# Front of an attention kernel: first chain in halves, second queries behind head 0's rotation, four table copies in one instruction

### Which function is being tuned?

```python
xn = layernorm(x)                                  # x: (8, 512, 128)
s = complex_attention(xn, Wq, Wk, Wv, Wo)          # one head over 512 tokens, "main"
# relative-position attention and top-4 mixture of experts:
z = layernorm(xn) * ln1_g + ln1_b
q, k, v = (z @ wq), (z @ wk), (z @ wv)             # 16 heads of 8
p = sinusoid(positions) @ wp
ac = einsum('bihd,bjhd->bhij', q, k)
bd = einsum('bihd,phd->bhip', q, p)[..., i - j + S - 1]
att = softmax((ac + bd) / sqrt(8))
src = xn + einsum('bhij,bjhd->bihd', att, v) @ wo
x2 = layernorm(src) * ln2_g + ln2_b
gate = top4(sigmoid(x2 @ sel_w))                   # 32 experts
ffn = src + sum_e gate_e * (relu(x2 @ keys_e) @ values_e)
out = x + s * silu(ffn)
```

### What was edited?

The first four token tiles are transposed in two halves into two PSUM banks, with the weight products of quad 0 and of quad 1 behind one half each; the eviction to `xfT`, the matmul, the eviction and the combination of quad 0's queries are made per half of 256 tokens. Quad 1's queries go from the first chain into the front steps, behind `turn(0)`. The four copies of `k_b` (twice) and of `k_a` (once) become one instruction with a broadcast source. The weights of `wq_first` come first in their pack, which is loaded by two DMAs instead of one.

```diff
-    "front": [("wk", P), ("wq_first", 2 * P)],
+    "front": [("wq_first", 2 * P), ("wk", P)],
...
+        query_halves = (ps_guard[:, 0, 0:2 * P], ps_score[:, 0, 0:2 * P])
...
-            for name, src in (("first", first_in), ("front", front_in), ("back", back_in)):
-                eng.dma_start(packs[name], src).then_inc(s[f"{name}_in"], 16)
+            eng.dma_start(packs["first"], first_in).then_inc(s["first_in"], 16)
+            eng.dma_start(packs["front"][:, 0:P], front_in[:, 0:P]).then_inc(s["query_in"], 16)
+            eng.dma_start(packs["front"][:, P:3 * P], front_in[:, P:3 * P]).then_inc(s["front_in"], 16)
+            eng.dma_start(packs["back"], back_in).then_inc(s["back_in"], 16)
...
+            def quad_weights(q):
+                o, at = (acc, ps_score[:, 0, :])[q // 2], q % 2 * 2 * P
+                if q == 2:
+                    wait("back_in", 16)
+                    wait("turn_q_done", 1)
+                mm(o[:, at:at + 2 * P], wp4[q], span2, start=q % 2 == 0, stop=False,
+                   skip_group_check=True)
+                i = mm(o[:, at + RF:at + D], ident, own, start=False, stop=q % 2 == 1, skip_group_check=True)
+                if q % 2:
+                    i.then_inc(s["w_ps"], 1)
...
-            for t in range(T):
-                wait("zn_ready", t + 1)
-                i = tr(ps_turn[:, 0, t * P:(t + 1) * P], zn[:, t, :], ident)
-            i.then_inc(s["zT_ps"], 1)
-            wait("turn_in", 16)
-            turn_weights(0)
+            for half in range(2):
+                for t in range(2):
+                    wait("zn_ready", 2 * half + t + 1)
+                    i = tr(ps_turn[:, half, t * P:(t + 1) * P], zn[:, 2 * half + t, :], ident)
+                i.then_inc(s["zT_ps"], 1)
+                if half == 0:
+                    wait("turn_in", 16)
+                quad_weights(half)
+            wait("query_in", 16)
+            for half in range(2):
+                wait("xfT_ready", half + 1)
+                mm(query_halves[half], wq4[0], xfT[:, 2 * half * P:(2 * half + 2) * P], start=True, stop=True)\
+                    .then_inc(s["q_ps"], 1)
             wait("front_in", 16)
-            wait("xfT_ready", 1)
-            query(0)
             mm(ps_score[:, 1, :], wk, xfT[:, :], start=True, stop=True).then_inc(s["k_ps"], 1)
-            query(1)
...
             for n in front_steps:
                 ready(n - LEAD)
+                if n == -FIRST:
+                    query(1)
...
-            turn_queries(0)
+            for half, tokens in enumerate((late_tokens, early_tokens)):
+                wait("q_signed_done", half + 1)
+                i = eng.scalar_tensor_tensor(turn_q[:, 0, tokens], query_halves[half], q_low, q_signed[:, 0, tokens].bitcast(F32),
+                                             ALU.mult, ALU.subtract)
+            i.then_inc(s["turn_q_done"], 1)
...
-                for g in slots:
-                    i = eng.activation(k_b[:, g, :], part("k_b"), ACT.Copy)
-                i.then_inc(s["kb_copied"], 1)
+                eng.activation(k_b[:, slots.start:slots.stop, :], part("k_b").unsqueeze(1).to_broadcast([P, len(slots), S]), ACT.Copy)\
+                    .then_inc(s["kb_copied"], 1)
...
-            eng.activation(xfT[:, :], ps_turn[:, 0, :], ACT.Identity, bias=norms[:, 1:2], scale=norms[:, 0:1])\
-                .then_inc(s["xfT_ready"], 1)
+            for half, tokens in enumerate((late_tokens, early_tokens)):
+                wait("zT_ps", half + 1)
+                eng.activation(xfT[:, tokens], ps_turn[:, half, 0:2 * P], ACT.Identity, bias=norms[:, 1:2], scale=norms[:, 0:1])\
+                    .then_inc(s["xfT_ready"], 1)
             turn_weights(0)
-            query(0)
+            for half, tokens in enumerate((late_tokens, early_tokens)):
+                wait("q_ps", half + 1)
+                eng.activation(q_signed[:, 0, tokens], query_halves[half], ACT.Copy, scale=q_sign)\
+                    .then_inc(s["q_signed_done"], 1)
...
-                        for g in range(QH, 2 * QH):
-                            i = eng.activation(k_a[:, g, :], part("k_a"), ACT.Copy)
-                        i.then_inc(s["ka_copied_a"], 1)
+                        eng.activation(k_a[:, QH:2 * QH, :], part("k_a").unsqueeze(1).to_broadcast([P, QH, S]), ACT.Copy)\
+                            .then_inc(s["ka_copied_a"], 1)
```

More of the change, by code:

```diff
@@ L264, in build @@
                  "score_ps exp_done pv_done oT_done oTT_ps rhead_done attn_done "
-                 "chunk_hi chunk_lo chunk_hi_v chunk_lo_v pick_done xn_rstd bias_done main_hi_done main_lo_done mg_ps "
+                 "chunk_hi chunk_lo chunk_hi_v chunk_lo_v pick_done bias_done main_hi_done main_lo_done mg_ps "
                  "mmax_done mrow_done mmaxT_ps mmaxT_done mainrow_in mscore_ps "
@@ L268, in build @@
                  "attnT_ps attnT_ready wo_ps src2_done bvar brstd z2_ready z2T_ps x2T_ready x2_hi_done "
-                 "x2_lo_done logit_ps esel_done dve_chain gate_ready gateT_ps first_sent gateT_done hid_ps "
+                 "x2_lo_done logit_ps esel_done dve_chain gate_ready gateT_ps first_sent query_in gateT_done hid_ps "
                  "relu_done gsel_ps stored_gated fused_gated hid_hi_done hid_lo_done held_hi_done held_lo_done "
@@ L622, in _ @@
             mm, tr, wait = eng.matmul, eng.transpose, lambda name, n: eng.wait_ge(s[name], n)
+            def quad_weights(q):
[8 more added lines that the diff above has]
+                    i.then_inc(s["w_ps"], 1)
             def turn_weights(n):
-                o = (acc, ps_score[:, 0, :])[n]
-                if n == 1:
-                    wait("back_in", 16)
                 for q in range(2 * n, 2 * n + 2):
[L630 to L634, removed]
+                    quad_weights(q)
             def query(q):
@@ L1079, in turn_queries @@
             def turn_queries(q):
-                wait("q_signed_done", q + 1)
+                wait("q_signed_done", q + 2)
                 eng.scalar_tensor_tensor(turn_q[:, q, :], query_bank[q], q_low, q_signed[:, q, :].bitcast(F32),
@@ L1326, in query @@
             def query(q):
-                wait("q_ps", q + 1)
+                wait("q_ps", q + 2)
                 eng.activation(q_signed[:, q, :], query_bank[q], ACT.Copy, scale=q_sign).then_inc(s["q_signed_done"], 1)
             wait("first_in", 16)
-            wait("zT_ps", 1)
-            eng.activation(xfT[:, :], ps_turn[:, 0, :], ACT.Identity, bias=norms[:, 1:2], scale=norms[:, 0:1])\
-                .then_inc(s["xfT_ready"], 1)
+            for half, tokens in enumerate((late_tokens, early_tokens)):
+                wait("zT_ps", half + 1)
+                eng.activation(xfT[:, tokens], ps_turn[:, half, 0:2 * P], ACT.Identity, bias=norms[:, 1:2], scale=norms[:, 0:1])\
+                    .then_inc(s["xfT_ready"], 1)
             turn_weights(0)
-            query(0)
+            for half, tokens in enumerate((late_tokens, early_tokens)):
+                wait("q_ps", half + 1)
+                eng.activation(q_signed[:, 0, tokens], query_halves[half], ACT.Copy, scale=q_sign)\
+                    .then_inc(s["q_signed_done"], 1)
             wait("k_ps", 1)
@@ L1518, in _ @@
             wait("var_ready", 2)
-            eng.tensor_tensor(rstd[:, 0, :], var[:, 0, :], minus_half[:, 0, :], ALU.pow).then_inc(s["xn_rstd"], 1)
+            eng.tensor_tensor(rstd[:, 0, :], var[:, 0, :], minus_half[:, 0, :], ALU.pow).then_inc(s["rstd_ready"], 1)
             def add(h):
@@ L1554, in ready @@
                         low(QH * r + h)
-            wait("xn_rstd", 1)
+            wait("rstd_ready", 2)
             for t in range(T):
```

### Where does the old version spend its time?

One profiled execution on the slowest core, in us unless ns is written; L12 is line 12 of the kernel. 1 busy time (PEld: TensorE's weight loads), 2 busy tenths in 40 slices (PEclk: granted clock), 3 DMA queues, 4 the chain that ended last, 5 costly groups with the idle time before them and its releaser, 6 DMA issues.

```text
span 162.8 us, 2449 instructions; the slowest of 8 cores (161.8 to 162.8 us)
## 1 busy us (share of the span) xinstructions
PE 155.4 (95%) x773; PEld 107.0 (66%) x773; DVE 119.2 (73%) x239; ACT 102.7 (63%) x197; POOL 101.1 (62%) x90
## 2 busy tenths in 40 slices
PE   5899999999999999999999999999999999999980
PEld 2266775766474756567464735888777888888970
DVE  3538999999596987969682884548679955699154
ACT  3067897998468795778584963636866661486021
POOL 5495778499778675699940330061069999997021
PEclk9999999999999999999999999999999999999998
DMA  5892530354230300303230244000069999400001
GB/s 95 220 322 93 179 114 20 92 150 125 65 108 14 117 0 3 117 25 97 65 93 3 64 133 131 0 0 0 18 116 317 268 312 248 161 4 0 0 0 66
DMA packets 8053, 16.10 MB, mean 99 GB/s; under 512 B 1188, under 2 KB 2664, under 8 KB 8040
## 3 DMA queue, kind: packets, MB, share of 16 engines
q1 hardware_dynamic: 7464, 15.03, 31.6%
q10 hardware_dynamic: 576, 0.92, 2.5%
HBM read 13.58 MB, written 0.85 MB: 89 GB/s over the span
## 4 chain that ended last, share of the span: by engine, by line
PE 75%; issue 8%; DVE 7%; POOL 4%; DMA 2%; ACT 1%; POOLq 0%; DVEq 0%
PE ps_score L757 8%; PE ps_acc L771 7%; PE ps_score L758 7%; PE ps_guard L713 5%; PE ps_turn L713 4%; PE ps_acc L975 3%; PE ps_acc L978 3%; PE ps_acc L976 3%; DVE rowmax L1098 3%; DMA xin<-x 2%; PE ps_score L952 2%; PE ps_score L958 2%; PE ps_turn L952 2%; PE ps_turn L953 2%; PE ps_turn L958 2%
## 5 line engine op out<-in xcount | busy, mean ns | idle before, releaser
L1098 DVE TENSOR_REDUCE rowmax<-ps_guard 128x1 f32<-128x512 f32 x34 | 22.7, 682 | 8.1 <-PE ps_guard L713 8.0
L1537 POOL TENSOR_TENSOR u_b<-rot_a,u_a 78x512 fp32r<-78x512 f32 x16 | 20.9, 1305 | 10.7 <-ACT u_a L1350 10.5
L1525 POOL TENSOR_TENSOR rot_a<-rot_a,rot_b 128x512 f32<-128x512 f32 x16 | 20.5, 1281 | 4.7 <-DVE rot_b L1094 4.5
L757 PE MATMUL ps_score<-u_a,k_a 128*128 128x512 f32 x56 | 23.0, 411 | 0.1
L758 PE MATMUL ps_score<-u_b,k_b 107*128 107x512 f32 x56 | 22.1, 396 | 0.0
L1591 POOL TENSOR_TENSOR u_b<-prob,u_a 128x512 fp32r<-128x512 f32 x12 | 15.2, 1324 | 9.1 <-ACT u_a L1476 9.1
L1098 DVE TENSOR_REDUCE rowmax<-ps_turn 128x1 f32<-128x512 f32 x30 | 19.9, 683 | 0.1
L1421 ACT ACTIVATE prob<-ps_score 128x512 f32<-128x512 f32 x28 | 16.5, 598 | 4.6 <-PE ps_score L758 4.0
L1421 ACT ACTIVATE over_vals<-ps_score 128x512 f32<-128x512 f32 x24 | 14.1, 595 | 7.3 <-PE ps_score L758 7.3
L771 PE MATMUL ps_acc<-prob,vhead 128*32 128x512 f32 x64 | 16.5, 604 | 0.0
L757 PEld LDWEIGHTS ps_score<-u_a,k_a 128*128 128x128 f32 x56 | 10.5, 188 | 6.5 <-issue 2.3
(11 more groups left out here) (270 smaller groups left out, 401.6 us busy)
## 6 DMA issues: line engine op xcount, KB each, us to landing
k_b<-spill_gate SPq DMA_DIRECT2D x5, 512.0 KB, 9.5
k_a<-spill_gate SPq DMA_DIRECT2D x5, 512.0 KB, 10.2
stage<-in_keys SPq DMA_DIRECT2D x8, 256.0 KB, 3.0
stage<-in_values SPq DMA_DIRECT2D x8, 256.0 KB, 2.9
u_b<-u_a SPq DMA_DIRECT2D x8, 112.0 KB
prob<-in_main SPq DMA_DIRECT2D x1, 643.0 KB, 9.9
spill_k<-u_b SPq DMA_DIRECT2D x2, 256.0 KB, 2.2
vals_hi<-turn_w SPq DMA_DIRECT2D x8, 64.0 KB, 2.0
```

The costliest lines, as they stand in the source:

```text
L757: mm(o, k_a[:, slot(h), keys_at], u_a[:, slot(h), :], start=True, stop=False)
L1098: eng.tensor_reduce(rowmax[:, n // TICKS, n % TICKS:n % TICKS + 1], work["guard", n][0], X, ALU.max)\
L1525: eng.tensor_tensor(rot_a[:, h % 2, :], rot_a[:, h % 2, :], rot_b[:, h % 2, :], ALU.add)\
L1537: eng.tensor_tensor(u_b[0:D, slot(h), :], rot_a[0:D, h % 2, :], u_a[0:D, slot(h), :].bitcast(F32), ALU.subtract).then_inc(s["u_lo_done"], 1)
```

### How long did it take before?

| | |
|---|---|
| median of 3 runs | 164.17 us (164.05 to 164.21) |
| profiled execution | 164.58 us, span of its slowest core 162.8 us |
| PE busy | 155.4 us (95%) |
| VectorE (DVE) busy | 119.2 us (73%) |
| ScalarE (ACT) busy | 102.7 us (63%) |
| GpSimd (POOL) busy | 101.1 us (62%) |
| chain that ended last | PE 75%, issue 8%, DVE 7%, POOL 4%, DMA 2%, ACT 1% |

### What happened to the run time?

The kernel now needs 1.4% more time.

| | before | after |
|---|---|---|
| median of 4 runs each | 164.19 us (164.05 to 164.71) | 166.5 us (166.29 to 167.09) |
| profiled execution | 164.58 us | 166.39 us |
| span of the slowest core | 162.8 us | 164.6 us |

The ratio is 1.0139, with a 95% interval of 1.0117 to 1.0162. The page of the changed kernel shows hardly any difference by sums: its VectorE digits, to be read against those of the earlier trace rows, still stand at nine from the fifth slice to the tenth.

A forecast was written before the change was run, and what follows sets the result against it. VectorE was taken to bound the front. Minus 0.4, plus 0.5 to 0.7, gave plus 0.1 to 0.3 us at the start of its full stretch; likeliest 164.3 us, no measurable change, range 163.6 to 165.0 us.

The forecast's parts named there:

- The earlier first rotation: Start of the front: halves overlap query matmul, eviction and combination; first rotation 0.3 to 0.5 us sooner, near 12.8 us.
- The later second weights: Second turn weights, behind the moved second query matmul (1.02 us) on TensorE: 0.1 to 0.3 us later.
- VectorE's idle time in front of the second queries: Before second queries and weights, VectorE spends the 0.4 us lead again as idle time.
- The merged copies, zero: Four copies on ScalarE, 2.18 us before, may shrink, but ScalarE isn't the limiter there: worth zero.
- the sum: Minus 0.4, plus 0.5 to 0.7: plus 0.1 to 0.3 us at the start of VectorE's full stretch.
- The bound: VectorE bounds the front; the change is worth as much as it moves VectorE's unbroken stretch, beginning at 13.21 us.
- the slow one of 164.9 us: Second queries' and weights' evictions queue before head 0's high part; VectorE, TensorE each lose about 0.7 us; slower by over 0.2%: 0.30.

### Why was the prediction wrong?

The prediction was 164.3 us, no measurable change, within 163.6 to 165.0 us; the kernel took 166.5 us, 1.39% longer than before.

The main cause is a collision that the change brought about between two instructions it does not touch. VectorE copies the key table into two slots of `k_a` while GpSimd computes the low part `u_b` of head 0. The one that started second waited for the other. Before, VectorE was first by 0.27 us and its copy took 0.68 us on each core. Counted from the normalisation of the tokens, the change let GpSimd's low part start 0.17 us sooner and the copy, behind VectorE's second turn weights, 0.26 us later. So GpSimd was first by 0.16 us, and the copy took 1.68 us on seven of eight cores; on the eighth, where late tables put GpSimd second again, it took 0.68 us. With GpSimd made to start after the copy, and all else of the change kept, the copy took 0.68 us and the kernel 164.74 us, 0.24% over the kernel before instead of 1.39%.

The stall acts twice.

- **In every core with the long copy, about 1.2 us.** On the slowest core VectorE has no idle time from the copy to past the transpose of the row maxima at 33.50 us. So head 1's rotation starts 1.20 us later after the normalisation (1.00 us of it the longer copy, the rest its later start of 0.26 us; the medians of the cores don't add up to the last digit), and 1.21 us later is still what head 15's rotation shows.
- **In some cores, about 1 us more.** TensorE waits 0.64 us for the late rotation. On 12 of 32 core executions (four runs of eight cores) the mean granted clock came out under 0.99; on the one of them that is traced it went to 0.50 of full speed, 1.2 in place of 2.4 GHz, for about 3 us, from 2 us after that wait. The Trainium skill, page "TensorE: Matmul & The Clock Gate", Part 1, states that the clock gate follows how busy the engine has been recently, with 1.2 GHz as its idle and 2.4 GHz as its busy level; the trace shows both levels. The cores under 0.99 ended at a median of 164.4 us, the others at 163.3 us, and the slowest of eight sets the time: in three of the four runs it was one of them. In the fourth it was a core at full clock that had waited 1.05 us for a late load at 127 us, which is not shown to come from the change. With three unused matmuls in TensorE's wait, none of 80 core executions fell under 0.99, and the loss was 0.60% although the copy was just as late.

Point by point:

- **The earlier first rotation: right.** 0.3 to 0.5 us less was said; measured was 0.38 us as the median, and 0.53 us on the three quickest cores. In the reading behind it a wait of ScalarE of 0.37 us was counted into the 3.17 us from the eviction of the first turn weights to the rotation, though it ends where that stretch begins, at 10.04 us.
- **The later second weights: right.** 0.1 to 0.3 us later was said, from the second query matmul standing behind head 0's products; measured was 0.26 us. VectorE's idle time in front of the second queries, which was forecast with it, is there: 0.64 us on the slowest core, for ScalarE's eviction of them.
- **The merged copies, zero: not contradicted.** A group of four fell from 2.18 to 1.91 us on ScalarE. With the second queries back in their old place, the rest of the change, these copies among it, gave 164.27 us, ratio 0.9992 (0.9972 to 1.0011). The copies alone were not run.
- **The step that failed: the sum.** It added shifts and took for granted that all that VectorE does between its second weights and head 1's rotation would take as long as before. Its result, "plus 0.1 to 0.3 us at the start of VectorE's full stretch", left out the copy, whose length depended on its place ahead of GpSimd: the copy's growth was put at nothing, without a reason, and measured 1.00 us. That is larger than any term of the sum. The profile of before held the hint: GpSimd's low part of head 0 took 1.55 us where the later ones took 1.29 us, so it was already waiting for something, with a lead of 0.27 us between them. With the copy held back behind it, in the kernel before, it took 1.28 us.
- **The bound: right, but taken too narrowly.** That VectorE's stretch sets the front holds: what the copy lost is still there at head 15. That a wait of TensorE can cost more than its own length was in no branch of the prediction, not in the slow one of 164.9 us either. That branch had named a queue on ScalarE, of second queries and second weights ahead of head 0's high part. Such a queue was there, but small: on the slowest core the high part started at 15.26 us, when the eviction of the second weights (14.67 us, 0.69 us long) was all but done, and from head 0's rotation to its high part it took 3.00 us in place of 2.68. Even so the high part came 0.15 us sooner after the normalisation than before, as the median, and the loss arose elsewhere.

What stays open: which core falls to the lower clock cannot be told from these traces, as two cores with the same 0.64 us of idle time went different ways. The last 0.24% with the copy put first (interval 0.01 to 0.46%) is compatible with the 0.20 us by which head 1's rotation is still later than before (9.84 against 9.64 us after the normalisation); that it is the cause is not shown.

### What carries over to other kernels?

Before two engines' work is shifted against each other, look for pairs of VectorE copies and GpSimd instructions that already touch in the trace, and read from their durations who waits: an order that holds by 0.27 us is an accident, and here a wait that wrote it down left 0.24% of a loss of 1.39%. Where one engine's stall makes TensorE idle, look at the granted clock of all cores, not only of the one whose timeline is read: the time is that of the slowest core. A change that frees one engine earlier is to be followed to what that engine then runs into.

### What was not expected of the hardware?

- A VectorE stall of 1.67 us, put by hand into the kernel before, cost 3.5 us: 1.5 us in cores that kept their clock, and more in the 16 of 32 that did not.
- A TensorE wait of 0.64 us was followed by the lower clock on some cores, and with the wait filled on none. On the traced one the clock came down not in the wait but about 2 us after it, in a stretch in which TensorE was busy all the time, and 128x512 products that took 0.40 us took 0.63 us.
- One instruction with a broadcast source for four copies of 512 elements took 1.91 us against 2.18 us for the four: 0.09 us for each of the three that it saves.
